# A graph network on one core: the opening stage written anew, spans checked by group on partitions

### What does this kernel compute?

```python
# x: (6250, 96) float32; src, dst: 206250 edges, sorted by dst; edge_attr: (206250, 32)
deg = segment_sum(ones, dst, N)
mean_agg = lambda h: segment_sum(h[src], dst, N) / maximum(deg, 1.0)[:, None]
n1 = mean_agg(x)
n2 = mean_agg(n1)
x = layernorm(x + 0.5 * n1 + 0.5 * n2)
e = concat([x[src], edge_attr])
msg = gelu(e @ mW1 + mb1) @ mW2 + mb2
gate = sigmoid(gelu(e @ gW1 + gb1) @ gW2 + gb2)
agg = segment_sum(msg * gate, dst, N)
y = x + gelu(concat([x, agg]) @ uW1 + ub1) @ uW2 + ub2
out = layernorm(x + layernorm(y) * ln_g + ln_b)
```

### What does the change do?

The opening stage is written anew. `dst` is turned tile by tile on TensorE (15 small transposes), so that the least and greatest target of each tile are found by reductions along the free axis with the groups on the partitions; the span test then works on 128 by 15 numbers. The source rows are cast, turned and kept by ScalarE, and `high` comes from adding and subtracting a large number (rounding) instead of an integer mask; `low` follows from it. The key's offset per tile is gone: each tile compares with its own stretch of `iota_key`. The places of the chunks are found on VectorE inside the first chunk (`find_places`), the wide groups inside the second (`find_wide`). ScalarE clears `acc`, ahead of the first pass and between the passes. Between the passes the means have homes of their own, and all but the last are added to `x` by GpSimd after the second pass's gathers; the edge extents move into the second pass; `match_gathered` there compares with a copy of the ramp in PSUM. TensorE's first multiply waits for the parts of `x` one by one and not for all of them.

Diff, cut to its core (most of the removed lines of the opening are in the functions shown above; sizes and buffers are left out):

```diff
         def nbr(c):
-            return [t0, t3][c % 2][:, :, :]
+            if c == NC - 1:
+                return t0[:, :, :]
+            words = C * D
+            home = [okey_all[:, 0:4 * words].bitcast(F32), ol_all[:, 0:4 * words].bitcast(F32),
+                    key[:, GTILES:GTILES + 2 * words]][c // 2]
+            return home[:, c % 2 * words:(c % 2 + 1) * words].rearrange("p (c f) -> p c f", c=C)
...
-            pool.wait_ge(s_meta, 1)
+            pool.wait_ge(s_src_kept, 7)
             gather_x(0)
-            for c in range(NC):
-                pool.wait_ge(node1.copied, c + 1)
-                pool.wait_ge(s_twice, c + 1)
+            def add_mean(c):
                 nc.gpsimd.tensor_tensor(x_of(c), x_of(c), nbr(c), ALU.add).then_inc(s_half, 1)
-            pool.wait_ge(node1.turned, NC)
-            nc.gpsimd.memset(acc[:, :], 0.0).then_inc(s_cleared, 1)
+            pool.wait_ge(s_twice, NC)
+            pool.wait_ge(node1.copied, NC)
+            add_mean(NC - 1)
             gather_x(1)
+            for c in range(NC - 1):
+                add_mean(c)
...
+            by_tile = dst_f[:, 0:NQ * QT].rearrange("p (n t) -> p t n", t=QT)
+            for b in range(NB):
+                n_ = min(P, NQ - b * P)
+                for t in range(QT):
+                    mm = nc.tensor.transpose(dst_turned[0:n_, b * QT + t, :], by_tile[:, t, b * P:b * P + n_], ident[:, :])
+                    if (b * QT + t) % 4 == 3 or (b == NB - 1 and t == QT - 1):
+                        mm.then_inc(s_dst_turned, 1)
+            pe.wait_ge(s_dst_set, 2)
+            for t in range(QT):
+                mm = nc.tensor.transpose(last_turned[:, t, :], dst_last.rearrange("p (n t) -> p t n", t=QT)[:, t, :],
+                                         ident[:, :])
+            mm.then_inc(s_dst_turned, 1)
...
+            act.wait_ge(s_iota, 1)
+            for a, b in ((0, AW // 2), (AW // 2, AW)):
+                nc.scalar.copy(acc[:, a:b], iota[0:DA, 0:1].to_broadcast([DA, b - a])).then_inc(s_cleared, 1)
+            act.wait_ge(s_src, 64)
+            nc.scalar.copy(src_rows_f[:, :, :], src_rows_i[:, :, :]).then_inc(s_src_set, 1)
+            half = NG // 2
+            act.wait_ge(s_iota, 2)
+            for n, (h, a, b) in enumerate(((0, 0, 5), (0, 5, 8), (1, 0, 2), (1, 2, 7), (1, 7, 8))):
+                o = h * GT + a
+                act.wait_ge(s_src_turned, [1, 2, 2, 3, 4][n])
+                bank, at = [5, 6, 7, 4][o // 5], o % 5 * half
+                nc.scalar.copy(src_f.rearrange("p (h g t) -> p h t g", h=2, t=GT)[:, h, a:b, :],
+                               psum[:, bank, at:at + (b - a) * half].rearrange("p (t g) -> p t g", t=b - a))\
+                    .then_inc(s_src_kept, 1)
+            act.wait_ge(s_src_kept, 5)
+            act.sem_inc(s_src_kept, 1)
+            nc.scalar.copy(row_index[:, :], src_f[:, 0:GTILES]).then_inc(s_src_kept, 1)
...
+                if isinstance(c, int) and c == SLABS - 1:
+                    act.wait_ge(s_placed, 1)
...
+            def clear_sums(c):
+                cols = acc[:, c * CN:(c + 1) * CN if c < NC - 1 else AW]
+                act.wait_ge(node1.turned, c + 1)
+                nc.scalar.copy(cols, iota[0:DA, 0:1].to_broadcast([DA, cols.shape[1]])).then_inc(s_cleared, 1)
...
+            dve.wait_ge(s_pool_const, 3)
+            nc.vector.tensor_copy(iota[:, :], iota_i[:, 0:P]).then_inc(s_iota, 1)
+            nc.vector.tensor_scalar(iota_lo[:, :], iota_i[:, 0:P], float(P), None, ALU.subtract)
+            step(nc.vector.tensor_scalar(iota_key[:, :], iota_i, 1.0, None, ALU.add))
             step(nc.vector.tensor_copy(step_f, step_i))
...
+            step(nc.vector.tensor_scalar(step_in, step_f, 0.0, None, ALU.is_ge))
             step(nc.vector.scalar_tensor_tensor(out=step_in, in0=step_f, scalar=float(QW), in1=step_in, op0=ALU.is_lt,
                                                 op1=ALU.mult))
-            nc.vector.tensor_tensor(step_at, step_f, step_in, ALU.mult)
-            rel_by = rel.rearrange("p (c i) -> p c i", i=CP)
-            step(nc.vector.tensor_tensor(rel_by, by_chunk, chunk_base.unsqueeze(2).to_broadcast([P, NCH, CP]),
-                                         ALU.subtract))
+            step(nc.vector.tensor_tensor(step_at, step_f, step_in, ALU.mult))
             nc.vector.tensor_reduce(step_sum, step_at, AX_X, ALU.add)
...
+            dve.sem_inc(s_iota, 1)
+            dve.wait_ge(s_dst, 16)
+            nc.vector.tensor_copy(dst_f, dst_i).then_inc(s_dst_set, 1)
+            dve.wait_ge(s_dst_set, 1)
+            last_groups = dst_f[:, (NB - 1) * P * QT:NQ * QT]
+            nc.vector.scalar_tensor_tensor(out=dst_last, in0=last_groups, scalar=float(N), in1=last_groups, op0=ALU.is_lt,
+                                           op1=ALU.mult).then_inc(s_dst_set, 1)
+            nc.vector.tensor_scalar(dst_scaled[:, 0:NQ * QT], dst_f[:, 0:NQ * QT], float(NT), None, ALU.mult)
+            full = (NB - 1) * QT
+            for turned_, a, b in ((2, 0, 8), (3, 8, full)):
+                dve.wait_ge(s_dst_turned, turned_)
+                nc.vector.tensor_reduce(tile_min[:, a:b], dst_turned[:, a:b, :], AX_X, ALU.min)
+            dve.wait_ge(s_dst_turned, 4)
+            step(nc.vector.tensor_reduce(tile_min[0:GLAST, full:], dst_turned[0:GLAST, full:, :], AX_X, ALU.min))
+            step(nc.vector.tensor_reduce(group_base, tile_min.rearrange("p (q t) -> p q t", t=QT), AX_X, ALU.min))
+            for q in range(NB):
+                n_ = min(P, NQ - q * P)
+                last = nc.vector.tensor_scalar(group_diag[0:n_, q, 0:n_], ident[0:n_, 0:n_], group_base[0:n_, q:q + 1],
+                                               -float(NT), ALU.mult, ALU.mult)
+            dve.wait_ge(s_dst_turned, 5)
+            nc.vector.tensor_reduce(tile_max[0:GLAST, full:], last_turned, AX_X, ALU.max).then_inc(s_base_diag, 1)
+            nc.vector.tensor_reduce(tile_max[:, 0:full], dst_turned[:, 0:full, :], AX_X, ALU.max).then_inc(s_base_diag, 1)
+            dve.wait_ge(s_base_diag, 2)
+            over_base = group_base.unsqueeze(2).to_broadcast([P, NB, QT])
+            for tiles_ in (tile_min, tile_max):
+                last = nc.vector.tensor_tensor(tiles_.rearrange("p (q t) -> p q t", t=QT),
+                                               tiles_.rearrange("p (q t) -> p q t", t=QT), over_base, ALU.subtract)
             step(last)
...
+            nc.vector.tensor_tensor(tile_min, tile_min, span_from, ALU.is_lt)
+            step(nc.vector.tensor_tensor(tile_max, tile_max, span_to, ALU.is_ge))
+            step(nc.vector.tensor_tensor(outside, tile_min, tile_max, ALU.max))
+            step(nc.vector.tensor_reduce(group_wide, outside.rearrange("p (q t) -> p q t", t=QT), AX_X, ALU.max))
+            step(nc.vector.scalar_tensor_tensor(out=group_wide, in0=group_wide, scalar=FAR, in1=group_base, op0=ALU.mult,
+                                                op1=ALU.add))
+            dve.wait_ge(s_base_spread, 1)
+            for q in range(NB):
+                n_ = min(P, NQ - q * P)
+                last = nc.vector.tensor_scalar(group_diag[0:n_, q, 0:n_], ident[0:n_, 0:n_], group_wide[0:n_, q:q + 1],
+                                               None, ALU.mult)
+            last.then_inc(s_wide_diag, 1)
+            dve.wait_ge(s_src_kept, 6)
+            scaled = dst_i.bitcast(F32)[:, 0:NQ * QT]
+            high_f = src_rows_wide[:, 0:NQ * QT]
+            step(nc.vector.tensor_scalar(scaled, src_f[:, 0:NQ * QT], P / 2 + 0.5, 1.0 / P, ALU.add, ALU.mult))
+            step(nc.vector.tensor_scalar(high_f, scaled, WHOLE, -WHOLE, ALU.add, ALU.add))
+            nc.vector.tensor_copy(high[:, 0:NQ * QT], high_f)
+            nc.vector.scalar_tensor_tensor(out=low[:, 0:NQ * QT], in0=high_f, scalar=-float(P), in1=src_f[:, 0:NQ * QT],
+                                           op0=ALU.mult, op1=ALU.add)
+            counted_tiles = slice(GTILES, NQ * QT)
+            step(nc.vector.tensor_tensor(key[:, counted_tiles], high_f[:, counted_tiles], dst_scaled[:, counted_tiles],
+                                         ALU.add))
             gq = GTURNS * CP
...
-            step(nc.vector.memset(acc[:, :], 0.0))
+            key_by = key[:, 0:NQ * QT].rearrange("p (n t) -> p n t", t=QT)
+            step(nc.vector.tensor_tensor(key_by[:, gq:, :], key_by[:, gq:, :],
+                                         base_spread[:, gq:].unsqueeze(2).to_broadcast([P, NQ - gq, QT]), ALU.add))
             dve.sem_inc(s_meta, 1)
+            by_chunk = base_far.rearrange("p (c i) -> p c i", i=CP)
+            def find_places():
+                dve.wait_ge(s_wide_spread, 1)
+                nc.vector.tensor_copy(base_far[:, 0:512], far_spread[0])
+                step(nc.vector.tensor_copy(base_far[:, 512:NQ], far_spread[1]))
+                step(nc.vector.tensor_reduce(chunk_base, by_chunk, AX_X, ALU.min))
```

(160 more changed lines are left out.)

85 lines of the change are left out of this document (16 added, 69 removed).

### Where does the old version spend its time?

The page is one execution under the profiler, slowest core; times in us unless marked ns, Lnnn a source line. Parts: engine busy times, 40 slices in busy tenths (PEclk is TensorE's granted clock), DMA queues, the critical chain, the costliest instruction groups (busy, mean ns, idle before and its releaser), DMA issues. The chain is left out here.

```text
span 3405.7 us, 53318 instructions
## 1 busy us (share of the span) xinstructions
PE 2502.6 (73%) x15506; PEld 2120.0 (62%) x15507; DVE 2095.2 (62%) x4641; ACT 820.5 (24%) x1119; POOL 2294.1 (67%) x2263
## 2 busy tenths in 40 slices
PE   2999999997999975666666666666666666666665
PEld 1777777775777765656566565656656656565653
DVE  8999999986332254555555555555555555555557
ACT  2555555551000021121212121212121212112111
POOL 4665565506777716777777777777777777777755
PEclk6999999998999986776777767777677776867767
DMA  4644444416877723333333333333333333333321
GB/s 97 204 165 155 164 172 166 153 68 202 278 258 262 260 69 89 91 93 91 93 92 93 91 93 91 93 91 93 91 93 92 93 92 93 92 92 93 91 69 29
DMA packets 206842, 416.29 MB, mean 122 GB/s; under 512 B 76543, under 2 KB 158016, under 8 KB 193482
## 3 DMA queue, kind: packets, MB, share of 16 engines
q0 software_dynamic: 105024, 201.96, 23.2%
q1 hardware_dynamic: 101770, 213.75, 17.8%
HBM read 317.44 MB, written 98.09 MB: 122 GB/s over the span
## 5 line engine op out<-in xcount | busy, mean ns | idle before, releaser
L626 POOL DMA_INDIRECT room<-hidden_table,idx x1612 | 1525.5, 946 | 505.3 <-issue 490.8
L911 PE MATMUL psum<-w_edge_sb,ea_sb 128*128 128x192 f32 x3232 | 999.8, 496 | 520.2 <-DVE room L1557 518.7
L911 PEld LDWEIGHTS psum<-w_edge_sb,ea_sb 128*128 128x128 f32 x3232 | 923.2, 308 | 548.9 <-DVE room L1557 533.0
L710 PE MATMUL psum<-x,room 128*128 128x291 bf16 (+1 forms) x5488 | 767.4, 289 | 11.4 <-DVE x L1354 11.4
L1557 DVE TENSOR_TENSOR room<-room,psum 128x768 f32<-128x768 f32 x404 | 367.4, 951 | 657.7 <-DMA room<-hidden_table,idx 646.9
L589 POOL DMA_INDIRECT room<-x_table,row_index x480 | 541.1, 1127 | 299.8 <-issue 176.6
L1021 ACT ACTIVATE room<-room 128x768 f32<-128x768 f32 x404 | 340.6, 843 | 1401.4 <-DVE room L1557 1397.3
L710 PEld LDWEIGHTS psum<-x,room 128*128 128x128 f16 x5488 | 536.0, 98 | 171.7 <-DVE x L1354 12.9
L892 PE MATMUL psum<-room 128*97 128x64 f32 x3224 | 319.7, 253 | 199.0 <-DVE room L1578 198.9
L892 PEld LDWEIGHTS psum<-room 128*97 128x97 f32 x3224 | 296.4, 168 | 270.3 <-issue 207.2
L992 ACT CAST room<-psum 128x784 f16<-128x784 f32 x448 | 361.8, 812 | 355.8 <-PE psum L703 355.3
(11 more groups left out here) (177 smaller groups left out, 1187.5 us busy)
## 6 DMA issues: line engine op xcount, KB each, us to landing
counts<-room SPq DMA_DIRECT2D x52, 1568.0 KB, 5.2
room<-counts SPq DMA_DIRECT2D x52, 1568.0 KB
ea_sb<-in_ea SPq DMA_DIRECT2D x202, 128.0 KB
room<-hidden_table,idx POOLq DMA_INDIRECT x1612
room<-x_table,row_index POOLq DMA_INDIRECT x480
hidden_table<-room SPq DMA_DIRECT2D x7, 672.0 KB, 3.5
x_table<-x SPq DMA_DIRECT2D x1, 3601.5 KB, 23.7
x_table<-x SPq DMA_DIRECT2D x7, 514.5 KB, 4.9
```

What stands on the lines that cost most here:

```text
L626: pool.indirect_dma_start(hid[:, k, t, 0:D2], None, hidden_table, bass.IndirectOffsetOnAxis(ap=idx[:, k, t:t + 1].bitcast(U32), axis=0),). ...
L710: mm = nc.tensor.matmul(psum[0:CW, bank, 0:3 * width], slab[:, t * CW:(t + 1) * CW], x3[:, t, :, 0:width], start=(t == 0), stop=(t == NT - 1))
L911: mm = nc.tensor.matmul(pre_ps[h][:, t, :], ea_sb[:, k, h * P:h * P + P], w_edge_sb[:, t, :], start=True, stop=True)
```

### What were the times without the change?

| | before |
|---|---|
| time, median of 3 runs (range) | 3400.25 us (3398.96 to 3402.44) |
| profiled execution, its own time | 3407.49 us |
| its span in the profile | 3405.7 us |
| mean granted TensorE clock | 0.815 |
| PE busy | 2502.6 us (73%) |
| DVE busy | 2095.2 us (62%) |
| POOL busy | 2294.1 us (67%) |
| ACT busy | 820.5 us (24%) |

### Did it help?

Slower: a run takes 469.6% more time than it did.

| | before | after |
|---|---|---|
| time, median (range) | 3400.8 us (3399.0 to 3402.4) | 19372.0 us (19370.2 to 19373.4) |
| ratio to the kernel before, 95% interval | 1 | 5.696 (5.687 to 5.706) |
| span of the profiled execution | 3405.7 us | 19371.6 us |
| mean granted TensorE clock | 0.815 | 0.555 |
| PE matmuls | 15506 | 135171 |

The page of the kernel after: its span, its busy times, three of its 40-slice rows, and the costliest groups of instructions (line, engine, operation, out<-in, count | busy us, mean ns | idle time before it and its releaser).

A forecast was written before the change was run, and what follows sets the result against it. The prediction took the opening to be bound by VectorE, from dst's arrival at 5.6 us to the first chunk's first copy at 69.1 us. Sum: 3400 - 38 + 9 + 4 - 8 = 3367 us, range 3355 to 3383 us.

The forecast's parts named there:

- The step that failed: Opening, VectorE: span test on full-width arrays leaves the chain, with integer mask, turned copies and others; first chunk near 31 us.
- The likeliest case: Whole kernel: 3367 us, range 3355 to 3383 us; chance 0.95 of being faster by over 0.2%.
- the strongest way to the other side: Split of x slowed beside VectorE's one-hot building; slabs, table later, later additions delay second pass's end: about 3410 us; slower 0.02.
- The opening was to be 38 us shorter: Opening on VectorE: work leaving the chain brings the first chunk from 69.1 us to near 31 us, 38 us gained.
- Finding the places and the wide groups: First two chunks: find_places and find_wide bring back 9 us, since VectorE sets the pace there.
- GpSimd's split of x: Beside the first chunk: the split is not shortened, and the table can be stored only when it is done.
- 4 us were set down for waiting on the first gathers: First pass: first gather comes some 17 us earlier, chunks 29 us earlier; 4 us taken for that.
- Between the passes 8 us were forecast: Between passes: half a us less per chunk, halving 3.0 us and two extents 1.84 us each leave: about 8 us.
- The late additions of the means: Second pass: the late additions fit behind the gathers, before the pass ends.

### Why was the prediction wrong?

**The main cause.** The new span test sends the last group, most of it padding, down the path for wide groups, and that path costs 8005 us in each of the two passes: a walk of 753 us through 537 groups and 391 windows of 18.55 us. Two of the group's three tiles are padding alone, with targets one above the group's least one, and the test wants at least 2 and at least 5 there. Together the two passes lose 16007 us of a span of 19372 us. With two operations added that lift tiles of padding out of the test's way (called the mended kernel from here on), it took 3362.6 us, 1.2% less than the kernel before; the kernel before, with only its own excuse for padding removed, took 19404 us.

**The step that failed** is the one that said of the span test only that it "leaves" VectorE's chain. The prediction priced the test as work and never asked whether the new test gives the same answer, so nothing stood in its sum of 3367 us for the wide path, which took 16007 us. Its answer decides the count of a loop whose price was nowhere in the profile of before, since the loop had never run. The code held what was needed: the removed test ended in a comparison of every target with `float(N)` joined by a maximum, and the new one has such a comparison for the tiles' greatest targets and none for their least. The likeliest case and the strongest way to the other side (3410 us) were both built from the rows alone, and rows can't show a branch that is not taken.

**The other terms**, judged by the mended kernel, whose profiled span is 41.8 us shorter than before (3405.7 - 3363.9):

- The opening was to be 38 us shorter. The first chunk began at 30.9 us and not at 69.1 us: 38.2 us. Right.
- Finding the places and the wide groups inside the first two chunks was to bring back 9 us. It took 4.6 and 4.2 us. Right.
- That the first chunk runs beside GpSimd's split of x was seen, but only the other side of it was feared, a split drawn out by VectorE, and nothing stood for it in the sum. The split was not drawn out: GpSimd had finished with x at 55.0 us, and before at 59.6 us. VectorE was: from the first copy of keys to the next it took 24.4 us and before 6.6 us, which cost 17.8 us. Held back until GpSimd had finished with x, the same operations took 6.6 us again, so the neighbour is the cause.
- 4 us were set down for waiting on the first gathers, since these were to come 17 us earlier and the chunks 29 us. The first gather came 27.2 us earlier (66.4 and not 93.6 us), and the chunks by less than that, because of the slow first one. Opening, places, wide groups and the slow first chunk give 38.2 - 8.8 - 17.8 = 11.6 us, and the first pass ended 13.6 us earlier, so no such loss shows. But terms of this size can't be read well: with the same work ahead of it and in it but for two operations of 0.15 us, the first pass ended at 751.9, 752.7 and 755.3 us in three kernels.
- Between the passes 8 us were forecast. From the last addition of the first pass to the first of the second it was 34.4 us and not 41.6 us: 7.2 us. That is near the number, but not by its terms. The terms named, half a microsecond for each of seven chunks, 3.0 us for the halving and 1.84 us for each of two extents, add up to 10.2 us and not 8. VectorE's subtractions fell from 2.12 to 0.86 us where GpSimd no longer adds, more than was assumed, and the halving of `inv_deg` from 3.03 to 0.18 us, while the extents still ran ahead of that first addition, beside TensorE. Counted to TensorE's first full product of the second pass instead, it was 30.2 us and not 41.5 us, 11.2 us less.
- The second pass itself was forecast unchanged and was 17.2 us shorter from its first addition to its last (393.7 and not 410.9 us). The term was missing: VectorE's comparison of the gathered tiles now reads its ramp from PSUM, and with the ramp put back into SBUF alone the pass took 410.3 us, so 16.6 us went away; the other 0.6 us is less than the same code differs from run to run.
- The late additions of the means were to fit behind the gathers. They did: they ended at 1155.9 us, and the pass at 1183.4 us. Behind the pass the kernel was 3.9 us shorter, which was not separated.

The missing 17.8 us and the missing 17.2 us nearly cancel, which is the larger part of why 3367 us stood so near to the 3362.6 us of the mended kernel. That closeness is luck and no sign that the account was whole. It says nothing either for the kernel that was to be forecast, whose time lay 16000 us away.

### What carries over to other kernels?

When a change rewrites a test that guards a slow path, price the slow path first and then ask, for the edge cases (padding, the last block, ties), whether the new test says the same as the old; here a wrong yes for one group in 538 was worth 4.7 times the whole kernel. In a page, look for lines that the kernel before does not have at all, and for instruction counts that factor into sizes of the program: 782 = 2 x 391 named the path and the number of groups before any experiment. And when work moves from ahead of a stage into it, look at what runs beside it then: the opening was 38 us shorter, and 18 of them went into a first chunk that ran beside GpSimd.

### What did the runs show of the hardware?

- VectorE's fp16 comparisons of 128x392 took 0.26 us each alone and 1.0 to 1.4 us each (6.2 to 8.2 us for six) while GpSimd did fp32 subtractions and additions on `x`. The Trainium skill, page "SBUF — State Buffer", section "Who interferes with whom", says that VectorE's `tensor_scalar`, `copy` and `cast` can take a port pair shared with GpSimd and that whichever comes first holds it for its whole instruction; the trace agrees that they hold each other up: with both at work, VectorE's comparisons stretched towards the length of one GpSimd operation each (1.4 to 2.0 us for most of those, against 1.4 us while VectorE stood still).
- A comparison on VectorE of the same length, 1.09 us in both forms, went with GpSimd gathers of 994 ns on average over the second pass when its ramp was in SBUF and of 946 ns when it was in PSUM, and that was worth 16.6 us of the pass, 12.1 us of them waits of PE for those rows. The Trainium skill, page "SBUF — State Buffer", section "Who interferes with whom", states that a VectorE instruction with two SBUF inputs contends with a GpSimd instruction that reads SBUF, and that one with at most one SBUF input, outside the modes that use two ports, does not; the direction agrees with these numbers, though no run here isolates which port the gather uses.
- A turn of a loop in which nothing is done is not free: 537 turns, each reading one value and skipping a branch, took 628.5 us on VectorE (1.17 us a turn) and 752.7 us on TensorE (1.40 us a turn), with no wait for another engine in the trace.
- In the wide path TensorE's granted clock stood at 0.50, the lower of its two levels (1.2 GHz), from the walk through the groups to the end of the windows, where PE was idle during the walk and 78% busy in the windows (5693 of 7258 us). Each window has 147 products of 16 columns in 12.42 us, 84 ns a product. What the higher clock would have given there was not measured.
